# Attention scores in an MLA and mixture-of-experts layer: two of four score tiles of each head as three float32r products, in the order 256, 512, 384, 128 keys

## The chip, the cores and the metric

The kernel runs on one core of a Trainium2 chip. The metric is the device time of one execution in microseconds, as the median of several runs. The engines are TensorE (PE, with its weight loads as PEld), VectorE (DVE), ScalarE (ACT), GpSimd (POOL) and SyncE (SP, which only issues DMAs here).

## The reference, cut to what matters

The layer adds three things for 8 sequences of 512 tokens with 256 features: the input, latent attention of 16 heads on the layer-normed tokens, and a mixture of experts (32 experts, 6 per token, and a shared one). What the change touches is the attention's scores:

```python
scores = jnp.einsum('bhqd,bhkd->bhqk', query, key) * scale
scores = jnp.where(causal[None, None, :, :], scores, -1000000000.0)
attn = jax.nn.softmax(scores, axis=-1)
out = jnp.einsum('bhqk,bhkd->bhqd', attn, value)
...
x = x + _L0_attn_ref(xn, ...) + _L0_ffn_ref(xn, ...)
```

All of it is float32.

## The kernel before

The program has four stages. `project` normalises the tokens, makes the latents, the keys and the routing, and the shared expert. `heads_first` does the attention of batches 0 to 3 while POOL scatters the tokens' rows to the slots of their experts. `experts` runs 224 tiles of 128 rows. `heads_last` does the attention of batches 4 to 7 while POOL gathers the experts' results. The two head stages (functions at lines 905 and 1374) are nearly the same code, and the change is made in both.

In the kernel the up-projections are absorbed, so that a head's query and key have 128 rows (64 latent, 64 rope), and a batch's keys `kt` [128, 512] serve all its heads. A head has four score tiles: query block n of 128 tokens against the first (n+1)*128 keys. A tile is one float32 `pe.matmul` into one of two PSUM banks (`s_ps[k % 2]`, k counts the tiles of a head), and it waits until DVE has read the tile two before it (`max_ready`). DVE's `maxima` adds the mask, writes the negated scores to `prob` and their extreme to `negmax`; ACT's `exps` makes the exponentials and row sums; PE's `turn` transposes the ten 128x128 blocks of the head before into `pt_ps`, ACT and DVE copy them out (`turned`), and every second head `values` multiplies two heads with the values. `piece`, four times a batch, multiplies four pairs of heads with the output weights.

Work is software pipelined by hand. Every engine walks the same steps g (one head each) in its own written order, and each engine runs its list strictly in that order. Queries are made by pairs of heads: in an even step PE makes the next pair's (`queries`: six float32r products, three for the latent rows, three for the rope rows), ACT copies the latent rows to `qt` (`queries_latent`), in the following odd step DVE makes rope (`queries_rope`: a shuffle, two products) and adds the even head's rope rows (`queries_sum(.., 0)`), and in the next even step the odd head's. A product of two float32 operands that are split into a high and a low float32r part is `product3` (line 60): hi*hi, hi*lo, lo*hi, each with its weights loaded. It is used for the queries (lines 113, 1548) and the pieces (1175, 1610), not for the scores.

The order of the tiles is `Q_ORDER = [3, 2, 1, 0]`: 512, 384, 256, 128 keys. In an even step PE's list is: a piece (some steps), tile k=0, the next pair's queries, tile 1, tile 2, turn of the head before, tile 3. In an odd step: tile 0, tile 1, `turn_norms` and `values`, tile 2, turn, tile 3. POOL in `heads_first` does per pair of heads six scatters (L1067), the spread of the inverse row sums (L1077, which `turn_norms` waits for) and `latent_lo` (L1072, after ACT's `latent_hi`); in `heads_last` it only gathers (L1519), and ACT and DVE do the spread and `latent_lo` (L1684, L1777).

Below, "plain pair" is a pair of heads without a piece, "piece pair" one whose even step begins with a piece. Pieces fall into pairs 2, 3, 6 and 7 of a batch, except that the first batch of a stage has none in pairs 2 and 3: 18 plain pairs and 14 piece pairs in each of the two stages.

Of the kernel before, what the change touches and what calls it, by code (L numbers as in the profile page):

```python
# [14 lines left out]
P = 128  # L15
# [19 lines left out]
ZCOLS = 2304  # L35
# [11 lines left out]
Q_ORDER = [3, 2, 1, 0]  # L47
# [70 lines left out]
def attention(nc, ctx, sem, x, wc, wqr, nopeT, dkT, dvT, wo, qscale, kvscale, rope, route_row, tile_no, sgu, sd,  # L118
# [5 lines left out]

    wq_s = [sb("wq_hi", [P, NP_, 2, P], F32R), sb("wq_lo", [P, NP_, 2, P], F32R)]
# [158 lines left out]
    heads_first(nc, ctx, sem, nqt, nkv, x_res, wq_s, wvo_s, kt_s, rope_t, ident, mask, ps,  # L284
# [605 lines left out]
class HeadsDone:  # L890

    def __init__(self, sem):
# [4 lines left out]
        self.q_turned, self.norms_turned, self.norms_copied = sem("q_turned"), sem("norms_turned"), sem("norms_copied")  # L897
        self.s_ready, self.max_ready, self.exp_done = sem("s_ready"), sem("max_ready"), sem("exp_done")
# [6 lines left out]
def heads_first(nc, ctx, sem, nqt, nkv, x_res, wq_s, wvo_s, kt_s, rope_t, ident, mask, ps,  # L905
# [14 lines left out]
    res = sb("f_res", [P, TT, H])  # L920
# [8 lines left out]
    qt = [[room_b.sb(f"f_qt{i}{j}", [P, S]) for j in range(2)] for i in range(2)]  # L929
    negmax = sb("f_negmax", [P, 2, TT])  # L930
# [21 lines left out]
    q_turned, norms_turned, norms_copied = done.q_turned, done.norms_turned, done.norms_copied  # L952
    s_ready, max_ready, exp_done = done.s_ready, done.max_ready, done.exp_done
# [57 lines left out]
    with nc.Block() as block:  # L1011
# [41 lines left out]
        def _(pool):  # L1053
# [15 lines left out]

            def latent_lo(b, q):  # L1070
# [10 lines left out]
            def step(bt, g):  # L1081
# [11 lines left out]
            pool.wait_ge(unit_ready, 1)  # L1093
            pipeline(step)(pool)
# [4 lines left out]
        def _(pe):  # L1099
# [112 lines left out]
        def _(act):  # L1212
# [4 lines left out]

            def exps(b, g, k):
# [918 lines left out]
```

## Time and profile before

| | us |
|---|---|
| three runs | 1381.52, 1383.71, 1385.44; median 1383.71 |
| the profiled execution | 1379.22 |
| its span, first to last instruction | 1377.3 |
| PE busy | 1286.7 (93%) |
| ACT busy | 858.1 (62%) |
| DVE busy | 842.3 (61%) |
| POOL busy | 616.4 (45%) |
| mean granted TensorE clock | 0.983 |

The head stages take about 188 to 605 and 954 to 1377 us of the span. [...] A float32 matmul shows as two records, a float32r one as one.

### The profile page before, as it was taken

The page shows a single profiled execution, that of the slowest core. Times are in us where ns is not written, and L with a number is a line of the kernel's source. Part 1 is how long each engine was busy: PE and PEld are TensorE (multiplying, and loading weights), DVE is VectorE, ACT ScalarE, POOL GpSimd, SP SyncE. Part 2 cuts the span into 40 slices and gives each one's busy share as a digit, 9 for nine tenths or more (in the row PEclk, how much of TensorE's full clock was granted, in tenths as well). Part 3 has the DMA queues.
Part 4 walks back from the last instruction along what each step waited for, and adds up shares of the span by engine and source line. Part 5 has one row for each costly group of instructions (what it writes and reads, how often), then busy time and mean ns, then how long its engine had stood idle before and what let it go on. Part 6 is the DMA issues. An engine that isn't in the chain of part 4 may idle for free. (4 is left out here: it accounts for less than half of the span.)

```text
span 1377.3 us, 24088 instructions
## 1 busy us (share of the span) xinstructions
PE 1286.7 (93%) x7385; PEld 957.9 (70%) x7385; DVE 842.3 (61%) x2695; ACT 858.1 (62%) x2326; POOL 616.4 (45%) x542
## 2 busy tenths in 40 slices
PE   4999759999999999969999999997999999999997
PEld 3666436767777677758788888886667766777765
DVE  4577678777787687723333333333777777777774
ACT  1455427776677577635556666664777777777673
POOL 1111118777775777720000000001888888887820
PEclk8999979999999999999999999998999999999999
DMA  9977663233326432259966666664655665765510
GB/s 343 404 271 276 245 235 120 100 105 112 112 101 254 159 101 88 90 157 328 334 218 195 184 186 186 193 184 125 104 88 90 128 100 87 132 106 89 98 26 31
DMA packets 147281, 223.24 MB, mean 162 GB/s; under 512 B 13847, under 2 KB 128215, under 8 KB 142295
## 3 DMA queue, kind: packets, MB, share of 16 engines
q1 hardware_dynamic: 99350, 157.72, 33.8%
q0 software_dynamic: 36864, 53.50, 18.7%
q10 hardware_dynamic: 10944, 10.49, 2.5%
q8 instruction: 65, 1.06, 0.3%
q14 instruction: 58, 0.47, 0.1%
HBM read 105.27 MB, written 116.39 MB: 161 GB/s over the span
## 5 line engine op out<-in xcount | busy, mean ns | idle before, releaser
L1519 POOL DMA_INDIRECT l_sums<-sorted_y,slot_no x192 | 299.3, 1559 | 421.6 <-DMA l_sums<-base_dram 363.4
L1067 POOL DMA_INDIRECT sorted_x<-f_xn_row,slot_no x192 | 204.8, 1067 | 49.3 <-issue 44.8
L1223 ACT ACTIVATE f_prob<-f_prob,f_negmax 128x512 f32<-128x512 f32 (+3 forms) x256 | 142.6, 558 | 121.1 <-DVE f_negmax L1294 119.9
L2069 DVE SCALAR_TENSOR_TENSOR act_f<-hidden,rows_in,ps 128x96 f32<-128x96 f32 x224 | 70.4, 314 | 229.8 <-ACT hidden L2032 229.6
L1672 ACT ACTIVATE l_prob<-l_prob,l_negmax 128x512 f32<-128x512 f32 (+3 forms) x256 | 141.6, 555 | 104.0 <-DVE l_negmax L1754 102.9
L1994 PE MATMUL ps<-wgu_sb,xt_e 128*128 x896 | 184.6, 329 | 0.5 <-issue 0.3
L1561 PE MATMUL ps<-l_kt,l_qt 128*128 128x512 f32 (+3 forms) x512 | 169.8, 446 | 5.3 <-DVE l_qt L1747 4.8
L1126 PE MATMUL ps<-kt_s,f_qt 128*128 128x512 f32 (+3 forms) x512 | 169.7, 446 | 4.9 <-DVE f_qt L1287 4.3
L1294 DVE CUSTOM_DVE_ANT_0 f_prob<-ps,mask_add 128x512 f32<-128x512 f32 (+3 forms) x256 | 120.6, 486 | 86.2 <-PE ps L1126 85.4
L1754 DVE CUSTOM_DVE_ANT_0 l_prob<-ps,mask_add 128x512 f32<-128x512 f32 (+3 forms) x256 | 120.6, 486 | 83.3 <-PE ps L1561 82.1
L1994 PEld LDWEIGHTS ps<-wgu_sb,xt_e 128*128 128x128 f32 x896 | 140.7, 191 | 2.7 <-issue 2.1
L2012 PE MATMUL ps<-wd_sb,at 96*128 x448 | 140.0, 394 | 1.0 <-issue 0.5
L2040 ACT ACTIVATE rows_out<-ps 128x256 f32<-128x256 f32 x224 | 86.0, 384 | 82.6 <-PE ps L2012 82.6
L1561 PEld LDWEIGHTS ps<-l_kt,l_qt 128*128 128x128 f32 x512 | 82.3, 190 | 42.0 <-DVE l_negmax L1754 13.5
L1126 PEld LDWEIGHTS ps<-kt_s,f_qt 128*128 128x128 f32 x512 | 82.1, 190 | 41.6 <-DVE f_negmax L1294 13.5
L2027 ACT ACTIVATE xt_e<-ps 128x256 f32<-128x256 f32 x224 | 84.6, 378 | 15.4 <-PE ps L1983 15.3
L1983 PE MATMUL ps<-ident,rows_in 128*128 128x128 f32 x448 | 86.6, 274 | 5.3 <-DMA rows_in<-sorted_x 2.5
L2032 ACT ACTIVATE hidden<-ps 128x96 f32<-128x96 f32 x224 | 56.3, 251 | 51.6 <-PE ps L1994 51.6
L1983 PEld LDWEIGHTS ps<-ident,rows_in 128*128 128x128 f32 x448 | 62.7, 141 | 29.7 <-DMA rows_in<-sorted_x 4.1
L1583 PE MATMUL ps<-ident,l_prob 128*128 128x128 f32 x640 | 80.3, 273 | 1.6 <-ACT l_prob L1672 1.6
L1148 PE MATMUL ps<-ident,f_prob 128*128 128x128 f32 x640 | 80.4, 273 | 1.4 <-ACT f_prob L1223 1.4
L1583 PEld LDWEIGHTS ps<-ident,l_prob 128*128 128x128 f32 x640 | 73.8, 140 | 8.1 <-ACT l_pt L1679 1.7
(192 smaller groups left out, 2623.0 us busy)
## 6 DMA issues: line engine op xcount, KB each, us to landing
sorted_x<-zeros SPq DMA_DIRECT2D x14, 2304.0 KB, 10.1
rows_in<-sorted_x SPq DMA_DIRECT2D x112, 288.0 KB, 3.1
sorted_y<-rows_out SPq DMA_DIRECT2D x112, 256.0 KB, 2.1
wgu_sb<-in_wgu SPq DMA_DIRECT2D x16, 384.0 KB, 5.7
x_in<-in_x SPq DMA_DIRECT2D x8, 512.0 KB, 10.4
xn_dram<-xn SPq DMA_DIRECT2D x8, 512.0 KB, 4.1
base_dram<-x_in SPq DMA_DIRECT2D x8, 512.0 KB, 3.0
nqt_dram<-nqt_out SPq DMA_DIRECT2D x8, 512.0 KB, 3.9
```

The source lines that it names most:

```text
L1067: pool.indirect_dma_start(sorted_x, bass.IndirectOffsetOnAxis(ap=slot_no[:, t, k:k + 1], axis=0), xn_row[buf][:], None).then_inc(scattered ...
L1126: mm = pe.matmul(s_ps[k % 2][:, 0:w], qt[g // 2 % 2][g % 2][:, n * P:w], kt_s[:, b, 0:w], start=True, stop=True)
L1223: act.activation(prob[:, i, qt, 0:w], prob[:, i, qt, 0:w], ACT.Exp, bias=negmax[:, i, qt:qt + 1], scale=-1.0, accum_out=rowsum[:, g // 2 % ...
L1294: dve.tensor_tensor_reduce(prob[:, i, qt, 0:w], s_ps[k % 2][:, 0:w], mask[:, S - w:S], -1.0, -MASKED, ALU.add, ALU.min, negmax[:, i, qt:qt ...
L1519: pool.indirect_dma_start(sums[n % NSUM][:, t, :], None, sorted_y, bass.IndirectOffsetOnAxis(ap=slot_no[:, TT * GROUPS[n] + t, k:k + 1], a ...
L1561: mm = pe.matmul(s_ps[k % 2][:, 0:w], qt[g // 2 % 2][g % 2][:, n * P:w], kt[b - HB][:, 0:w], start=True, stop=True)
L1583: mm = pe.transpose(pt_ps[:, at:at + P], prob[:, g % 2, qt_no, kt_no * P:(kt_no + 1) * P], ident[:])
L1672: act.activation(prob[:, i, qt, 0:w], prob[:, i, qt, 0:w], ACT.Exp, bias=negmax[:, i, qt:qt + 1], scale=-1.0, accum_out=rowsum[:, g // 2 % ...
L1754: dve.tensor_tensor_reduce(prob[:, i, qt, 0:w], s_ps[k % 2][:, 0:w], mask[:, S - w:S], -1.0, -MASKED, ALU.add, ALU.min, negmax[:, i, qt:qt ...
L1983: mm = pe.transpose(xt_ps[par][:, kc * P:(kc + 1) * P], rows_in[j // 2 % AHEAD][:, par, kc * P:(kc + 1) * P], ident[:])
L1994: mm = pe.matmul(gu_ps[1 - par], xt[1 - par][:, kc, :], wgu_sb[kc][:, bass.ds(owner, 1), :].rearrange("p a f -> p (a f)"), start=kc == 0, ...
L2012: pe.matmul(y_ps[1 - par], at[1 - par][:], wd_sb[:, bass.ds(owner, 1), :].rearrange("p a h -> p (a h)"), start=True, stop=True)\
```

## The change

The tiles' order becomes 256, 512, 384, 128 keys. The tiles with 512 and 384 keys become `product3` of query and key parts; those with 256 and 128 stay one float32 matmul. For this ACT copies query blocks 2 and 3 of every head to float32r (`queries_hi`, 128x256) and DVE subtracts that from the original (`queries_lo`, 128x256); the keys are split once per batch (`keys_hi` on ACT, `keys_lo` on POOL, 128x512), for the next batch in step 8. Tile k=1 waits for `q_lo`, and in a batch's first head for `k_lo`. DVE's shuffle of the next pair's rope rows moves to the end of the even step, and the even head's `queries_sum` to right behind `queries_rope`, ahead of the maxima of tile 2. `ZCOLS`, the width of the tile of zeros from which `sorted_x` is filled, is halved (the same bytes in descriptors of half the size), and `res` is allocated in another place. The core of the diff, where it is the same for both head stages as in the first:

```diff
-ZCOLS = 2304
+ZCOLS = 1152
...
-Q_ORDER = [3, 2, 1, 0]
+Q_ORDER = [1, 3, 2, 0]
+FIRST_SPLIT = 2
...
+    q_s = [[sb(f"f_q_{part}{i}", [P, S - FIRST_SPLIT * P], F32R) for i in range(2)] for part in ("hi", "lo")]
+    k_s = [[sb(f"f_k_{part}{i}", [P, S], F32R) for i in range(2)] for part in ("hi", "lo")]
...
+            def keys_lo(b):
+                pool.wait_ge(k_hi, b + 1)
+                pool.tensor_tensor(k_s[1][b % 2][:], kt_s[:, b, :], k_s[0][b % 2][:].bitcast(F32), ALU.subtract)\
+                    .then_inc(k_lo, 1)
...
                 if g < NH:
                     scatter(TILES * bt.now + p, par)
+                if g == NH // 2 and bt.following is not None:
+                    keys_lo(bt.following)
...
+                if k == 1:
+                    pe.wait_ge(q_lo, NH * b + g + 1)
+                    if g == 0:
+                        pe.wait_ge(k_lo, b + 1)
...
-                mm = pe.matmul(s_ps[k % 2][:, 0:w], qt[g // 2 % 2][g % 2][:, n * P:w], kt_s[:, b, 0:w], start=True, stop=True)
+                if n >= FIRST_SPLIT:
+                    rows = slice((n - FIRST_SPLIT) * P, (n - FIRST_SPLIT + 1) * P)
+                    mm = product3(pe, s_ps[k % 2][:, 0:w], [q[g % 2][:, rows] for q in q_s],
+                                  [part[b % 2][:, 0:w] for part in k_s], True, True)
+                else:
+                    mm = pe.matmul(s_ps[k % 2][:, 0:w], qt[g // 2 % 2][g % 2][:, n * P:w], kt_s[:, b, 0:w], start=True, stop=True)
...
+            def queries_hi(b, h):
+                act.wait_ge(q_turned, NH * b + h + 1)
+                act.wait_ge(q_abs, NH * b + h + 1)
+                act.activation(q_s[0][h % 2][:], qt[h // 2 % 2][h % 2][:, FIRST_SPLIT * P:S], ACT.Copy).then_inc(q_hi, 1)
+
+            def keys_hi(b):
+                act.activation(k_s[0][b % 2][:], kt_s[:, b, :], ACT.Copy).then_inc(k_hi, 1)
...
                 if g < NH:
                     exps(bt.now, g, 0)
+                if g < NH and par == 0:
+                    queries_hi(bt.now, g + 1)
                 if nxt and par == 0:
                     queries_latent(*nxt)
...
                     latent_hi(b, h // 2)
+                if nxt and par == 1:
+                    queries_hi(nxt[0], 2 * nxt[1])
                 if g < NH:
                     exps(bt.now, g, 2)
+                if g == NH // 2 and bt.following is not None:
+                    keys_hi(bt.following)
...
+            def queries_lo(b, h):
+                dve.wait_ge(q_hi, NH * b + h + 1)
+                dve.tensor_tensor(q_s[1][h % 2][:], qt[h // 2 % 2][h % 2][:, FIRST_SPLIT * P:S],
+                                  q_s[0][h % 2][:].bitcast(F32), ALU.subtract).then_inc(q_lo, 1)
...
                 if nxt and par == 1:
                     queries_rope(*nxt)
+                    queries_sum(*nxt, 0)
                 if now:
                     maxima(bt.now, g, 2)
                 if nxt and par == 1:
-                    queries_sum(*nxt, 0)
+                    queries_lo(nxt[0], 2 * nxt[1])
+                if now and par == 0:
+                    queries_lo(bt.now, g + 1)
...
                 if par == 0 and bt.back(g, 1):
                     turned(*bt.back(g, 1))
+                if nxt and par == 0:
+                    queries_swap(*nxt)
```

## Rows read from the trace of the kernel before

**Rows 1.** Busy time by stretch: us, PE, PEld, DVE, ACT, POOL; clock, DMA share, GB/s.

```profile
188.00:605.00 417.00, 402.78 (x2368) 286.09 (x2368) 300.34 (x848) 277.08 (x705) 291.83 (x320) 0.99 0.37 127
954.00:1377.00 423.00, 402.65 (x2368) 286.77 (x2368) 301.13 (x848) 299.78 (x737) 299.30 (x192) 0.99 0.52 90
```

**Rows 2.** Timeline of PE, one plain pair of `heads_last`: start us, us, line, tile.

```profile
1108.55 1.24 PE L1561 MATMUL ps<-l_kt,l_qt 128*128 128x384 f32 x4
1109.62 1.25 PE L1583 MATMUL ps<-ident,l_prob 128*128 128x128 f32 x10
1110.71 1.89 PE L1561 MATMUL ps<-l_kt,l_qt 128*128 128x128 f32 x6
1112.44 0.60 PE L1569 MATMUL ps<-ident,l_spread 128*128 128x128 f32 x4
1112.97 2.37 PE L1598 MATMUL ps<-l_pt,l_nkv 128*64 128x512 f32 x16
...
1118.64 0.39 PE L65 MATMUL ps<-l_nqt,l_wq_lo_h 128*128 128x512 f32 x1
...
1119.55 1.24 PE L1561 MATMUL ps<-l_kt,l_qt 128*128 128x384 f32 x4
```

**Rows 3.** Timeline of PE in windows that part the third of these groups.

```profile
1110.93 1.02 PE L1561 MATMUL ps<-l_kt,l_qt 128*128 128x512 f32 x2
1111.80 0.81 PE L1561 MATMUL ps<-l_kt,l_qt 128*128 128x384 f32 x2
```

**Rows 4.** Timeline of PE in a piece: products of 256 columns.

```profile
1079.06 0.28 PE L63 MATMUL ps<-l_wvo_hi_h,l_lat_hi 128*128 128x256 f32 x1
...
1081.46 0.28 PE L65 MATMUL ps<-l_wvo_hi_h,l_lat_lo 128*128 128x256 f32 x1
```

**Rows 5.** Timelines around waits of score tiles: DVE, PE, PEld, and PE at the stage's start.

```profile
1116.47 0.68 DVE L1747 TENSOR_TENSOR l_qt<-l_qa,l_qb 64x512 f32<-64x512 f32 x1
...
1117.21 1.12 PE L1561 MATMUL ps<-l_kt,l_qt 128*128 128x512 f32 x2
...
1111.49 0.50 PEld L1561 LDWEIGHTS ps<-l_kt,l_qt 128*128 128x128 f32 x2 [0.36 <-DVE l_negmax L1754]
...
972.28 1.13 PE L1561 MATMUL ps<-l_kt,l_qt 128*128 128x512 f32 x2 [1.51 <-DVE l_qt L1747]
```

**Rows 6.** Timeline of ACT in the same plain pair.

```profile
1111.82 0.81 ACT L1679 ACTIVATE l_pt<-ps 128x768 f32<-128x768 f32 x1
...
1116.48 0.51 ACT L1672 ACTIVATE l_prob<-l_prob,l_negmax 128x256 f32<-128x256 f32 x1 [1.17 <-DVE l_negmax L1754]
...
1119.11 0.72 ACT L1672 ACTIVATE l_prob<-l_prob,l_negmax 128x512 f32<-128x512 f32 x1 [0.39 <-DVE l_negmax L1754]
```

**Rows 7.** Groups by line and form: count, busy us, mean ns, idle before.

```profile
L627 ACT ACTIVATE nkv_out<-kp 128x256 f32<-128x256 f32 x8 | 3.3, 409 | 0.0
L1240 ACT ACTIVATE f_lat_hi<-f_lat 128x512 fp32r<-128x512 f32 x32 | 19.7, 616 | 2.0 <-DVE f_lat L1312 2.0
L697 DVE TENSOR_TENSOR kp<-tkv,kvs_bc 128x256 f32<-128x256 f32 x8 | 3.3, 418 | 0.0
```

**Rows 8.** Timeline of POOL, one plain pair of `heads_first`.

```profile
236.05 1.27 POOL L1072 TENSOR_TENSOR f_lat_lo<-f_lat,f_lat_hi 128x512 fp32r<-128x512 f32 x1 [0.35 <-ACT f_lat_hi L1240]
237.48 1.37 POOL L1067 DMA_INDIRECT sorted_x<-f_xn_row,slot_no  x1 [0.15 <-issue]
239.15 0.96 POOL L1067 DMA_INDIRECT sorted_x<-f_xn_row,slot_no  x1 [0.30 <-issue]
...
241.54 1.03 POOL L1077 TENSOR_TENSOR f_spread<-f_rinv,f_one 128x512 f32<-128x512 f32 x1
```

**Rows 9.** Timelines of DVE and PE beside it.

```profile
237.30 0.68 DVE L1287 TENSOR_TENSOR f_qt<-f_qa,f_qb 64x512 f32<-64x512 f32 x1
...
244.30 0.60 PE L1134 MATMUL ps<-ident,f_spread 128*128 128x128 f32 x4
```

**Rows 10.** Waits of PE: us in total, times, longest.

```profile
PE ps L63 <- DVE l_lat_lo L1777: 7.5, 8, 2.3
```

More of the change, by code:

```diff
@@ L952, in heads_first @@
     q_turned, norms_turned, norms_copied = done.q_turned, done.norms_turned, done.norms_copied
+    q_hi, q_lo, k_hi, k_lo = done.q_hi, done.q_lo, done.k_hi, done.k_lo
     s_ready, max_ready, exp_done = done.s_ready, done.max_ready, done.exp_done
@@ L1268, in step @@
                     exps(bt.now, g, 3)
+            keys_hi(0)
             queries_latent(0, 0)
+            queries_hi(0, 0)
             pipeline(step)(act)
@@ L1393, in heads_last @@
     qt = [[room.sb(f"l_qt{i}{j}", [P, S]) for j in range(2)] for i in range(2)]
+    q_s = [[sb(f"l_q_{part}{i}", [P, S - FIRST_SPLIT * P], F32R) for i in range(2)] for part in ("hi", "lo")]
+    k_s = [[sb(f"l_k_{part}{i}", [P, S], F32R) for i in range(2)] for part in ("hi", "lo")]
     negmax = sb("l_negmax", [P, 2, TT])
@@ L1527, in step @@
                         gather(n, m)
+                if g == NH // 2 and bt.following is not None:
+                    keys_lo(bt.following)
+            keys_lo(HB)
             pipeline(step)(pool)
@@ L1560, in scores @@
                 w = (n + 1) * P
-                mm = pe.matmul(s_ps[k % 2][:, 0:w], qt[g // 2 % 2][g % 2][:, n * P:w], kt[b - HB][:, 0:w], start=True, stop=True)
+                if n >= FIRST_SPLIT:
+                    rows = slice((n - FIRST_SPLIT) * P, (n - FIRST_SPLIT + 1) * P)
+                    mm = product3(pe, s_ps[k % 2][:, 0:w], [q[g % 2][:, rows] for q in q_s],
+                                  [part[b % 2][:, 0:w] for part in k_s], True, True)
+                else:
+                    mm = pe.matmul(s_ps[k % 2][:, 0:w], qt[g // 2 % 2][g % 2][:, n * P:w], kt[b - HB][:, 0:w], start=True, stop=True)
                 mm.then_inc(s_ready, 1)
@@ L1665, in queries_latent, with queries_hi, keys_hi @@
                     act.activation(qt[p % 2][i][0:KVR, :], q_ps[0][i * KVR:(i + 1) * KVR, :], ACT.Copy).then_inc(q_abs, 1)
+            def queries_hi(b, h):
+                act.wait_ge(q_turned, NH * b + h + 1)
+                act.wait_ge(q_abs, NH * b + h + 1)
+                act.activation(q_s[0][h % 2][:], qt[h // 2 % 2][h % 2][:, FIRST_SPLIT * P:S], ACT.Copy).then_inc(q_hi, 1)
+            def keys_hi(b):
+                act.activation(k_s[0][b % 2][:], kt[b - HB][:], ACT.Copy).then_inc(k_hi, 1)
             def exps(b, g, k):
@@ L1708, in step @@
                     exps(bt.now, g, 0)
+                if g < NH and par == 0:
+                    queries_hi(bt.now, g + 1)
                 if nxt and par == 0:
@@ L1721, in step @@
                     latent_hi(b, h // 2)
+                if nxt and par == 1:
+                    queries_hi(nxt[0], 2 * nxt[1])
                 if g < NH:
                     exps(bt.now, g, 2)
+                if g == NH // 2 and bt.following is not None:
+                    keys_hi(bt.following)
                 if bt.back(g, 1):
@@ L1729, in _ @@
             load_base(0)
+            act.wait_ge(last.loaded, 16 * last.LOADS)
+            keys_hi(HB)
             queries_latent(HB, 0)
+            queries_hi(HB, 0)
             pipeline(step)(act)
@@ L1824, in step @@
                 if nxt and par == 1:
-                    queries_sum(*nxt, 0)
+                    queries_lo(nxt[0], 2 * nxt[1])
+                if now and par == 0:
+                    queries_lo(bt.now, g + 1)
                 if par == 1 and bt.back(g, 5):
@@ L1832, in step @@
                     turned(*bt.back(g, 1))
+                if nxt and par == 0:
+                    queries_swap(*nxt)
             dve.wait_ge(last.loaded, 16 * last.LOADS)
+            queries_swap(HB, 0)
             queries_rope(HB, 0)
             queries_sum(HB, 0, 0)
+            queries_lo(HB, 0)
             pipeline(step)(dve)
```

30 lines of the change are left out of this document (25 added, 5 removed).

## The prediction

> **What bounds the kernel now.** I read the page first: TensorE is busy for 93% of the span, but matmul records overlap, so that alone decides nothing. The busy times by stretch come next [rows 1]: in each head stage PE is busy for 95% or more, DVE, ACT and POOL for 66 to 72%. Then the timeline of one pair of heads [rows 2]. The reader is to see that PE's groups follow each other without a gap worth the name and that the pattern repeats: the same 384-key group starts at 1108.55 and at 1119.55, so a plain pair takes 11.0 us. The other engines' timelines [rows 6, 8, 9] show idle time that ends with a result of PE. So PE's stream sets the pace of a pair, and the question is whether the next-slower loop lies below the new PE time.
>
> What PE's pieces cost, from distances between starts: a float32 tile of 512 keys 0.87 (1110.93 to 1111.80), of 384 keys 0.64 (to 1112.44) [rows 2, 3], of 128 keys 0.22 (1110.71 to 1110.93), of 256 keys 0.43 (1108.55 to 1109.62 less 0.64). A float32r product of 512 columns 0.23 (1118.64 to 1119.55 is four of them) [rows 2]; of 256 columns 0.12 (20 steps from 1079.06 to 1081.46) [rows 4]; 384 columns lie between, 0.175.
>
> **PE's part of the change.** Tile 512: 3 x 0.23 = 0.69 for 0.87; tile 384: 3 x 0.175 = 0.525 for 0.64. That saves 0.18 + 0.115 = 0.295 a head, 0.59 a pair. The third weight load is inside the 0.23, since those rows load weights for each product too.
>
> Two short stops change places. Now the 512 tile of a new pair waits for the even head's rope rows: DVE's sum runs from 1116.47 to 1117.15, PE starts at 1117.21 [rows 5], some 0.2 with the exposed weight load. With the sum moved ahead of a maximum, it is done over a microsecond before PE comes: -0.2. But an odd head's tile 1 must wait until DVE has read the even head's last tile. That release comes 0.78 after that tile's start (1110.71 to 1111.49 [rows 2, 5]); today a 512 tile streams for 0.87 between them and hides it, then a 256 tile of 0.43, after the 0.22 of the last tile itself: 0.78 - 0.65 = 0.13, plus 0.1 of exposed weight load: +0.2. Net, PE's plain pair falls from 11.0 to 10.45, by 0.57. If that were all: 64 pairs x 0.57 = 36.5 us.
>
> **New work elsewhere.** Per pair: two `queries_hi` on ACT and two `queries_lo` on DVE, 128x256. The nearest rows are 0.41 (ACT) and 0.42 (DVE) [rows 7]; bounds 0.3 and 0.62 (the 128x512 copy in the same rows). DVE gets 64 x 0.42 = 27 us in each stage: (301 + 27) of some 410, 80% [rows 1], off the path as long as its waits fit. `queries_lo` stands ahead of the maximum of tile 3, the one PE now waits for; DVE has the time between the maximum of the 384 tile and the last tile, during which PE turns ten blocks (1.09, 1109.62 to 1110.71 [rows 2]). So 0.42 fits with about 0.3 to spare. Tile 1 waits for `queries_lo`, which ends before that maximum: no wait of its own. The shuffle is only moved, to where DVE otherwise waits.
>
> **ACT's loop in `heads_last`.** ACT's list is in order: exponentials of tile 2 of the odd head, copy of the turned blocks, ..., copy of the other head's (1111.82 to 1112.63), which `values` waits for; then PE's values, the odd head's tile 2, its maximum, and its exponentials again. In this circle there is slack today: ACT stands 0.39 before 1119.11, and `values` starts at 1112.97, 0.34 after the copy's end [rows 2, 6]. So the circle is 11.0 - 0.73 = 10.27 long. The change adds to it one `queries_hi` (0.41), tile 2 at 384 keys for 256 in PE's stream (0.525 for 0.43, +0.1) and in the maximum (+0.1), and 128 more columns among the exponentials (512 against 256 keys is 0.72 against 0.51 [rows 6], so +0.1): 10.27 + 0.71 = 10.98. That is above PE's 10.45 and as good as today's 11.0. So plain pairs of `heads_last` gain about 0.05, not 0.57. In piece pairs PE spends 24 products of 0.12, 2.9, on the piece [rows 4], ACT catches up, and the whole 0.57 is gained. In `heads_first` ACT copies less and has no spread to do: its circle is over 0.9 shorter and does not bind.
>
> **POOL in `heads_first`.** POOL waits only 0.35 for ACT in a plain pair of 11.0 [rows 8]: its own work is 10.65, already more than PE's new 10.45. And it gets slower. A scatter that runs into DVE's sum at 237.30 takes 1.37 where the next takes 0.96 [rows 8, 9]: two SBUF inputs on DVE cost POOL 0.41. `queries_lo` is such an instruction, twice a pair; it adds between 0 and 0.82, and I take 0.25, since not each falls on a scatter's start. POOL's pair is then 10.9. The Trainium skill (SBUF — State Buffer, "Who interferes with whom") says that a DVE instruction with two SBUF inputs contends with a GpSimd instruction that reads SBUF, and that the one that came second is blocked for the whole instruction; by that each `queries_lo` could cost POOL its full length, and the first rival below is the result. The trace agrees as far as these two scatters show.
>
> What saves most of it is that POOL's spread runs ahead: it ends at 242.57, and PE turns it at 244.30 [rows 8, 9], 1.7 early; the shorter pair and later exponentials leave about 0.6. Two plain pairs in a row then lose 2 x 0.45 - 0.6, about 0.3; a piece pair repairs it. In the stage's first batch POOL starts late, behind the zeros' landing, and never gets ahead, so its six plain pairs gain 0.1 each. `keys_lo` on POOL (1.27, as the same form in rows 8) comes in step 8, between plain pairs, for three batches: 0 to 3.8 lost, I take 3.0.
>
> **The rest.** `keys_hi` on ACT, 0.62 [rows 7], lengthens the circle of a plain pair in `heads_last` three times: +1.9; in `heads_first` it is hidden by ACT's slack. PE waits 7.5 us in eight pieces for `latent_lo` on DVE [rows 10]; a 128x256 instruction takes the place of a longer one (0.69 for the sum) ahead of it: -1.5. At the start of `heads_last` PE stands 1.51 for the second pair's rope rows [rows 5], which now come earlier: -1.0; in `heads_first` POOL's late start takes that back. Zeros in descriptors of half the size move the same bytes: 0, bounds -2 to +2, because the last fills release POOL. In `heads_last` POOL's gathers run ahead and have time to wait for `keys_hi`.
>
> **Sum.** `heads_first`: 14 piece pairs x 0.57 = 8.0; 12 plain pairs x 0.57 less six times 0.3 = 5.0; the first batch's six 0.6; `keys_lo` -3.0: 10.6 gained. `heads_last`: 14 x 0.57 = 8.0; 18 x 0.05 = 0.9; -1.9; +1.5; +1.0: 9.5 gained. Together 20: the profiled execution's 1379.2 becomes 1359. That execution lies 4.5 below the runs' median, so the median goes from 1383.7 to about 1364. A measurement of this kernel can tell about 0.3%, 4 us, from no change.
>
> **Rivals.**
>
> *POOL is blocked in full.* Each `queries_lo` costs POOL 0.41: its plain pair is 10.65 + 0.82 = 11.5, above today's 11.0, and PE waits for the spread. `heads_first` then loses 18 x 0.5 = 9 and up to 3.8 for `keys_lo`, and gains 8 in piece pairs: 5 lost against 9.5 gained behind, about 1379. For it speaks the 1.37; against it that only one of the two scatters shown is hit. With some more lag in piece pairs, 1382. Chance 0.15.
>
> *All of PE's saving arrives.* ACT's new copy costs 0.3 and overlaps, POOL's lead holds: 64 x 0.57 plus 2 for the waits, 1345. Against it are two circles that I find at 10.9 and 10.98, for it that each is known to 0.3 only. Chance 0.17.
>
> *Slower: DVE comes late to the even head's last tile.* PE has no slack there any more: each 0.1 that DVE is later than the 0.3 to spare costs 64 x 0.1 = 6.4 us, in piece pairs too. It needs `queries_lo` held up behind `queries_hi`, which stands on ACT between the first exponentials and two latent copies and needs DVE's own sum first: a circle over two engines. From 0.6 late the gain is gone; at 0.9 late it is 64 x 0.6 = 38 lost against 20, about 1402. Against it: ACT would have that copy done some 1.5 us before DVE comes to it. Chance 0.13.
>
> My forecast has 0.55, with a range of its own of 1355 to 1373. The range over all goes from the full saving (1345) to the blocked POOL (1382); beyond lie most of the third rival and the edge of the second. Faster: 0.55 + 0.17 and a third of the first rival, 0.77; same 0.11; slower 0.12.
>
> **What the profile after would show.** Right: the product lines' records for 512 score columns 0.23 apart; plain pairs of `heads_first` 10.5 to 10.9 long, of `heads_last` about 10.95; PE waits at `values` for ACT's copy of the turned blocks (`heads_last`) and at `turn_norms` for POOL's spread (`heads_first`), neither of note today; POOL's wait for `latent_hi` gone in plain pairs. Wrong: if plain pairs of `heads_last` are near 10.5, ACT's circle was sized too long; if scatters take 1.37 on the whole, or pairs of `heads_first` exceed 11.0, the first rival holds; if PE's idle time sits ahead of tile 1 with DVE as the releaser, the third does. If score products are more than 0.25 apart, PE's saving itself was wrong.

## The result, and the profile after

| kernel | median | runs |
|---|---|---|
| before, run beside it | 1384.36 us (1381.52 to 1386.39) | 7 |
| changed | 1375.63 us (1370.40 to 1378.09) | 7 |

The ratio is 0.9936, 95% interval 0.9917 to 0.9954: faster by 8.7 us, where 20 were forecast. The profiled execution has a span of 1370.8 against 1377.3.

The busy time of the two head stages in the kernel after, in the columns of [rows 1]:

```profile
190.63:609.30 418.67, 395.27 (x2495) 307.12 (x2496) 339.04 (x912) 300.90 (x773) 293.89 (x325) 0.97 0.37 127
958.34:1370.80 412.46, 391.99 (x2496) 307.99 (x2496) 318.43 (x912) 320.18 (x805) 313.22 (x196) 0.98 0.54 92
```

PE's busy time fell in both stages, from 402.8 to 395.3 and from 402.7 to 392.0 [rows 1]. But `heads_first` now begins 2.7 us later and is no shorter than before, while `heads_last` is. DVE has the same 912 instructions in both, and needs 339 us for those of `heads_first`, 318 for the others.

The records of neighbouring matmuls overlap: below, a product of 512 columns is 0.40 long, and the next one starts 0.23 after it. So times of PE are read from start to start.

First blocks of `turn_norms`. The first two rows are a piece pair, the second of its two, in `heads_first` before; then come, after the change, the same pair, the two plain pairs behind it, and a plain pair of `heads_last`:

```profile
269.02 0.27 PE L1134 MATMUL ps<-ident,f_spread 128*128 128x128 f32 x1
282.72 0.27 PE L1134 MATMUL ps<-ident,f_spread 128*128 128x128 f32 x1
...
272.44 0.27 PE L1158 MATMUL ps<-ident,f_spread 128*128 128x128 f32 x1
285.84 0.27 PE L1158 MATMUL ps<-ident,f_spread 128*128 128x128 f32 x1
296.48 0.27 PE L1158 MATMUL ps<-ident,f_spread 128*128 128x128 f32 x1
307.41 0.27 PE L1158 MATMUL ps<-ident,f_spread 128*128 128x128 f32 x1
...
1052.35 0.27 PE L1649 MATMUL ps<-ident,l_spread 128*128 128x128 f32 x1
1062.90 0.27 PE L1649 MATMUL ps<-ident,l_spread 128*128 128x128 f32 x1
```

Plain pairs were 11.03 in both stages. They are 10.64 and 10.93 in `heads_first`, 10.55 in `heads_last`. The piece pair went from 13.70 to 13.40. From the first to the last such block, `heads_first` went from 380.6 to 379.2 us, `heads_last` from 381.5 to 370.6; the first block of all comes 3.3 later (211.2 to 214.5). Added up: +3.3 - 1.4 - 10.9 = -9.0. The stretch between the two stages is 1.0 longer and the end behind the last block 1.5, so the spans of the two profiled executions differ by 6.5; the medians of the runs differ by 8.7.

Where `heads_first` loses: PE, DVE and POOL after, the end of an even step.

```profile
303.78 0.34 PE L64 MATMUL ps<-f_k_hi,f_q_hi 128*128 128x384 f32 x1
303.96 0.34 PE L65 MATMUL ps<-f_k_lo,f_q_hi 128*128 128x384 f32 x1
...
305.41 0.82 PE L1150 MATMUL ps<-kt_s,f_qt 128*128 128x128 f32 x4
306.64 0.47 PE L64 MATMUL ps<-f_k_hi,f_q_hi 128*128 128x512 f32 x1 [0.41 <-DVE f_negmax L1345]
306.95 0.40 PE L65 MATMUL ps<-f_k_lo,f_q_hi 128*128 128x512 f32 x1
307.18 0.40 PE L66 MATMUL ps<-f_k_hi,f_q_lo 128*128 128x512 f32 x1
...
305.21 1.07 DVE L1337 TENSOR_TENSOR f_q_lo<-f_qt,f_q_hi 128x256 fp32r<-128x256 f32 x1
306.21 0.28 DVE L1345 CUSTOM_DVE_ANT_0 f_prob<-ps,mask_add 128x128 f32<-128x128 f32 x1
...
304.95 1.05 POOL L1088 TENSOR_TENSOR f_spread<-f_rinv,f_one 128x512 f32<-128x512 f32 x1
305.95 0.44 POOL L1067 TENSOR_TENSOR f_xn_row<-comb,f_one 128x32 f32<-128x32 f32 x1
```

`queries_lo` takes 1.07 instead of 0.42, from 305.21 until 0.28 after POOL's spread has ended at 306.00. The maximum of the even head's last tile follows it, and PE stands 0.41 for that maximum ahead of the odd head's 512-key tile. The groups of the two stages say that this is no single case (count, busy us, mean ns):

```profile
L1337 DVE TENSOR_TENSOR f_q_lo<-f_qt,f_q_hi 128x256 fp32r<-128x256 f32 x64 | 50.1, 782 | 0.5 <-ACT f_q_hi L1246 0.5
L1854 DVE TENSOR_TENSOR l_q_lo<-l_qt,l_q_hi 128x256 fp32r<-128x256 f32 x64 | 26.9, 421 | 0.5 <-ACT l_q_hi L1751 0.5
...
L1072 POOL DMA_INDIRECT sorted_x<-f_xn_row,slot_no x192 | 198.2, 1032 | 49.2 <-issue 44.5
L1083 POOL TENSOR_TENSOR f_lat_lo<-f_lat,f_lat_hi 128x512 fp32r<-128x512 f32 x32 | 41.0, 1282 | 45.8 <-ACT f_lat_hi L1274 45.6
```

The same instruction needs 782 ns beside POOL's two-input work and 421 in `heads_last`, where POOL mostly gathers. POOL's own large ones are not lengthened: `latent_lo` takes 1.28 and took 1.27 [rows 8]. Only the small instruction behind the spread is: 0.44 at 305.95, while `queries_lo` still runs, and 0.35 on the mean for 0.26 before.

PE's waits after, in `heads_first` and then in `heads_last` (us in total, times, longest), as in [rows 10]:

```profile
PE ps L64 <- DVE f_negmax L1345: 6.3, 10, 2.3
PE ps L1158 <- POOL f_spread L1088: 5.4, 3, 3.3
...
PE ps L64 <- DVE l_lat_lo L1885: 4.9, 8, 2.3
PE ps L1678 <- ACT l_pt L1769: 1.9, 4, 0.5
```

PE waits for ACT's copy at `values` in four pairs of `heads_last` only, 1.9 us in all: ACT's loop doesn't bind there as forecast.

Not every loss of `heads_first` is of this kind. By kinds of pairs, 13 plain pairs gained 3.7 us and 13 piece pairs 2.8; two pairs with `keys_lo` (12.17 each) lost 2.3, and two successive pairs near 450 us lost 2.8. Of these two, POOL, PE and then the columns of [rows 1]:

```profile
447.95 0.24 POOL L1067 TENSOR_TENSOR f_xn_row<-comb,f_one 128x32 f32<-128x32 f32 x1 [5.95 <-DMA f_xn_row<-xn_dram]
...
459.68 1.09 PE L1158 MATMUL ps<-ident,f_spread 128*128 128x128 f32 x4 [3.32 <-POOL f_spread L1088]
460.69 4.09 PE L1187 MATMUL ps<-f_pt,f_nkv 128*64 128x512 f32 x16
...
457.40:464.20 6.80, 4.52 (x16) 2.00 (x18) 3.34 (x5) 2.31 (x6) 5.85 (x7) 0.50 0.28 102
```

POOL stood 5.95 for a row of tokens, so the spread came late and PE stood 3.32 for it. In this idle time TensorE's granted clock fell to 0.50, which is 1.2 of 2.4 GHz, and stayed there for 6.8 us; the sixteen products with the values took 4.09 instead of 2.37 [rows 2]. The kernel before has the same stop, shorter: 4.96 and 2.47, and 3.4 us at the low clock. The two pairs were 13.67 and 15.40, where their like took 11.03 and 13.70, and became 16.25 and 15.62, where their like take 12.17 and 13.62.

### The profile page after: what moved, and what is told of

Its sections match the earlier page's. It is cut to its first block and busy times, and to the rows that moved or that the text cites. A ratio compares the mean times of both kernels' runs of the same rounds, so it can differ in the third digit from the quotient of the medians.

```text
span 1370.8 us, 25128 instructions
## 1 busy us (share of the span) xinstructions
PE 1268.6 (93%) x7640; PEld 999.6 (73%) x7641; DVE 898.7 (66%) x2823; ACT 902.1 (66%) x2462; POOL 631.3 (46%) x550
## 5 line engine op out<-in xcount | busy, mean ns | idle before, releaser
L1580 POOL DMA_INDIRECT l_sums<-sorted_y,slot_no x192 | 308.1, 1605 | 59.3 <-issue 57.6
L1072 POOL DMA_INDIRECT sorted_x<-f_xn_row,slot_no x192 | 198.2, 1032 | 49.2 <-issue 44.5
L1257 ACT ACTIVATE f_prob<-f_prob,f_negmax 128x256 f32<-128x256 f32 (+3 forms) x256 | 142.7, 558 | 84.1 <-DVE f_negmax L1345 82.0
L1762 ACT ACTIVATE l_prob<-l_prob,l_negmax 128x256 f32<-128x256 f32 (+3 forms) x256 | 141.6, 554 | 62.1 <-DVE l_negmax L1862 60.7
L1587 POOL TENSOR_TENSOR l_k_lo<-l_kt,l_k_hi 128x512 fp32r<-128x512 f32 x4 | 5.1, 1273 | 368.7 <-ACT l_k_hi L1755 368.7
L1862 DVE CUSTOM_DVE_ANT_0 l_prob<-ps,mask_add 128x256 f32<-128x256 f32 (+3 forms) x256 | 119.9, 486 | 51.4 <-PE ps L66 37.6
L1345 DVE CUSTOM_DVE_ANT_0 f_prob<-ps,mask_add 128x256 f32<-128x256 f32 (+3 forms) x256 | 117.7, 482 | 45.5 <-PE ps L66 40.5
L1187 PE MATMUL ps<-f_pt,f_nkv 128*64 128x256 f32 (+3 forms) x512 | 79.0, 452 | 0.0
L1678 PE MATMUL ps<-l_pt,l_nkv 128*64 128x256 f32 (+3 forms) x512 | 76.0, 439 | 2.3 <-ACT l_pt L1769 1.9
L2127 PEld LDWEIGHTS ps<-wd_sb,at 96*128 96x128 f32 x448 | 67.5, 191 | 14.3 <-issue 3.6
```

The source lines that it names most:

```text
L1072: pool.indirect_dma_start(sorted_x, bass.IndirectOffsetOnAxis(ap=slot_no[:, t, k:k + 1], axis=0), xn_row[buf][:], None).then_inc(scattered ...
L1257: act.activation(prob[:, i, qt, 0:w], prob[:, i, qt, 0:w], ACT.Exp, bias=negmax[:, i, qt:qt + 1], scale=-1.0, accum_out=rowsum[:, g // 2 % ...
L1345: dve.tensor_tensor_reduce(prob[:, i, qt, 0:w], s_ps[k % 2][:, 0:w], mask[:, S - w:S], -1.0, -MASKED, ALU.add, ALU.min, negmax[:, i, qt:qt ...
L1580: pool.indirect_dma_start(sums[n % NSUM][:, t, :], None, sorted_y, bass.IndirectOffsetOnAxis(ap=slot_no[:, TT * GROUPS[n] + t, k:k + 1], a ...
L1678: mm = pe.matmul(o_ps[par * KVR:(par + 1) * KVR, kt * P:S], nkv[half][:, kt, :], pt[:, par, PT_AT[kt]:PT_AT[kt] + w], start=kt == 0, stop= ...
L1762: act.activation(prob[:, i, qt, 0:w], prob[:, i, qt, 0:w], ACT.Exp, bias=negmax[:, i, qt:qt + 1], scale=-1.0, accum_out=rowsum[:, g // 2 % ...
```

## The experiments

My theory from these rows: POOL's spread and `latent_lo`, each with two SBUF inputs, hold DVE's `queries_lo` up, and a late DVE eats the gain of `heads_first`. Rivals: the scatters do it; POOL's own loop is the bound; the tile order is at fault. Sixteen kernels ran. Lengths of a stage are from the first to the last first block of `turn_norms`, each in one profiled execution. The kernel before, run beside each of them, had medians of 1382 to 1386.

| run | median us | ratio to before, 95% | heads_first | heads_last | mean `queries_lo`, first / last, ns |
|---|---|---|---|---|---|
| before | | | 380.6 | 381.5 | |
| changed | 1375.63 | 0.9936 (0.9917 to 0.9954) | 379.2 | 370.6 | 782 / 421 |
| last_only | 1372.07 | 0.9917 (0.9898 to 0.9935) | 379.8 | 370.6 | none / 420 |
| first_only | 1387.81 | 1.0019 (1.0005 to 1.0033) | 378.8 | 381.5 | 782 / none |
| zeros_half | 1387.05 | 1.0024 (1.0011 to 1.0037) | 381.9 | 381.5 | |
| inverses_later | 1393.54 | 1.0067 (1.0046 to 1.0087) | 397.5 | 370.6 | 1028 / 421 |
| spread_on_act | 1368.28 | 0.9891 (0.9872 to 0.9910) | 373.3 | 370.7 | 546 / 421 |
| shared_as_last | 1365.74 | 0.9871 (0.9849 to 0.9894) | 370.1 | 370.6 | 424 / 421 |
| before_shared | 1383.94 | 0.9993 (0.9979 to 1.0008) | 381.5 | 381.7 | |
| first_keys_dve | 1371.73 | 0.9918 (0.9897 to 0.9938) | 376.7 | 370.6 | 735 / 421 |
| last_spread_pool | 1389.80 | 1.0042 (1.0028 to 1.0055) | 379.4 | 383.3 | 788 / 591 |
| last_qhi_twice | 1382.18 | 0.9991 (0.9979 to 1.0003) | 379.3 | 376.7 | 804 / 421 |
| keys_odd | 1365.60 | 0.9864 (0.9841 to 0.9886) | 370.3 | 371.5 | 425 / 422 |
| keys_pool | 1363.93 | 0.9860 (0.9835 to 0.9885) | 370.0 | 369.4 | 433 / 429 |
| zeros_half_two | 1390.80 | 1.0036 (1.0023 to 1.0050) | 381.9 | 381.6 | |
| keys_pool_two | 1365.56 | 0.9854 (0.9832 to 0.9875) | 370.1 | 369.3 | 432 / 428 |
| zeros_half_late | 1382.36 | 1.0000 (0.9986 to 1.0015) | 381.9 | 381.6 | |
| keys_pool_late | 1360.95 | 0.9845 (0.9826 to 0.9865) | 369.9 | 369.4 | 424 / 429 |

**Which stage gains.** `last_only` has the change in `heads_last` alone, with the tile order and the zeros of before elsewhere; `first_only` has it in `heads_first` alone, with the zeros that belong to it.

```diff
+Q_ORDER_FIRST = [3, 2, 1, 0]      # last_only: heads_first of before
+Q_ORDER_LAST = [3, 2, 1, 0]       # first_only: heads_last of before
```

> The change in heads_last alone (heads_first, its tile order and the zeros as before). If the whole gain comes from heads_last, as the two traces read: front and heads_first last as long as before (first query product at about 188, heads_first 416.5), heads_last 408; the run is 10 us faster than before, near 1374, at least as fast as the whole change. If heads_first's part of the change does gain its share, as the prediction had it (10.6), this kernel is slower than the whole change by that much: 1380 or more against its 1375.

> The change in heads_first alone, zeros of half the width with it, heads_last as before. By the two traces, heads_first's part gains next to nothing and the zeros cost 2 to 3 us: 0 to 3 us slower than before, 1384 to 1387, plain pairs of heads_first 10.65 and 10.92, pairs with keys_lo 12.2. By the prediction's sum it would gain 10.6: 1373.

Both came as the traces read: one stage alone is as fast as the whole change, the other alone is 0.2% slower than before. `heads_first` has 1 to 2 us of its own, and the zeros take more.

**Moving the spread in time.** `inverses_later` makes the reciprocal, which releases the spread, behind `queries_lo`.

```diff
                 if now and par == 0:
                     queries_lo(bt.now, g + 1)
+                if par == 0 and bt.back(g, 2):
+                    b, h = bt.back(g, 2)
+                    inverses(b, h // 2)
...
-                if bt.back(g, 2):             # in between(), ahead of the 512-key maximum
-                    b, h = bt.back(g, 2)
-                    inverses(b, h // 2)
```

> The whole change, with DVE's reciprocal in heads_first moved from ahead of the 512-key maximum to behind queries_lo of the even step, so that POOL's spread, which waits for it, starts behind queries_lo and not under it. Theory (POOL's two-input instructions hold queries_lo up, so that DVE comes late to the even head's last tile): the mean of queries_lo falls from 0.78 to about 0.55, because the half beside latent_lo stays; PE's wait of 0.41 ahead of the odd head's 512-key tile goes; plain pairs from 10.64 and 10.92 to about 10.5, heads_first 5 to 9 us shorter, the run near 1368. Rival (POOL's own loop sets the pace of heads_first): the spread comes later, PE waits for it at turn_norms, plain pairs stay at 10.6 to 10.9 or grow, the run 1375 or more. Rival (the scatters hold queries_lo up): its mean stays near 0.78.

The even step's 32 `queries_lo` went to 0.42, as expected, but the run was slower than before: I had not asked what a later spread does to POOL's next work. The odd step of the same pair, POOL and then DVE of that run:

```profile
303.77 1.31 POOL L1083 TENSOR_TENSOR f_lat_lo<-f_lat,f_lat_hi 128x512 fp32r<-128x512 f32 x1
...
303.40 1.96 DVE L1337 TENSOR_TENSOR f_q_lo<-f_qt,f_q_hi 128x256 fp32r<-128x256 f32 x1
305.29 0.68 DVE L1355 COPY f_pt<-ps 128x512 f32<-128x512 f32 x1
```

POOL's list is in order, so `latent_lo` came later too and fell on the start of the odd step's `queries_lo`, which then took 1.96 and held up DVE's copy of the turned blocks; plain pairs became 11.2 and 11.55. The expected number was wrong; that a held `queries_lo` lengthens the pairs is confirmed with the other sign: of the 18.3 us that the stage grew, 6.9 are in the plain pairs and 6.4 in the first piece pairs.

**Taking the work off POOL.** `spread_on_act` moves the spread alone; `shared_as_last` moves the spread to ACT and `latent_lo` to DVE and lets ACT copy all of the even head's turned blocks, as `heads_last` has it. The scatters stay.

```diff
-                    spread_inverses(b, h // 2)      # POOL, even step
...
-                    latent_lo(b, h // 2)            # POOL, odd step
...
+                    spread_inverses(b, h // 2)      # ACT, behind exps(bt.now, g, 1)
...
+                    latent_lo(b, h // 2)            # DVE, ahead of maxima(bt.now, g, 3)
```

> The whole change, with the spread of heads_first alone moved from POOL to ACT; latent_lo and keys_lo stay on POOL. Theory now (a DVE instruction with two SBUF inputs is held while POOL runs one of its own, and the spread under the even step's queries_lo is what makes PE wait 0.41 at the odd head's 512-key tile): queries_lo of the even step takes 0.42, that beside latent_lo still 0.6 to 0.9, plain pairs of heads_first 10.55, the run near 1368. Rival (latent_lo under the odd step's queries_lo is what costs, as the moved reciprocal suggests with 1.77 for each): plain pairs stay at 10.65 or above, the run 1373 or more. A run at 1366, as with all jobs shared out, would say that latent_lo's place is without effect.

> The whole change, with heads_first's small jobs shared out as heads_last has them: the spread on ACT, latent_lo on DVE, and of the turned blocks ACT copies all 1280 columns of the even head; POOL keeps the scatters, their two small instructions and keys_lo. Theory (the spread and latent_lo on POOL hold queries_lo up): queries_lo takes 0.42 to 0.47, save in the pairs with keys_lo, plain pairs go to 10.55 as in heads_last, heads_first from 418.7 to about 409, the run near 1366. Rival (the scatters hold it up): queries_lo stays at 0.7 or more and the stage gets no shorter. Rival (the tile order with its late maximum is at fault, not POOL): plain pairs stay at 10.6 to 10.9.

With all three moved, the group and two starts of a pair of `heads_first`:

```profile
L1328 DVE TENSOR_TENSOR f_q_lo<-f_qt,f_q_hi 128x256 fp32r<-128x256 f32 x64 | 27.2, 424 | 0.5 <-ACT f_q_hi L1229 0.5
...
284.14 0.27 PE L1141 MATMUL ps<-ident,f_spread 128*128 128x128 f32 x1
294.71 0.27 PE L1141 MATMUL ps<-ident,f_spread 128*128 128x128 f32 x1
```

`queries_lo` is back at 424 ns with every scatter in place, and plain pairs are 10.57. So neither the scatters nor the tile order makes them longer. The spread alone gives plain pairs of 10.57 too.

The stage is 9.2 us shorter than in the changed kernel, but the hold is only a part of that. Plain pairs give 1.8 and the two pairs with `keys_lo` 2.2 (11.09 for 12.17). The two pairs near 450 us give 6.7: no spread of POOL is left for PE to wait for, and the granted clock from 445 to 478 us is 1.00 (0.90 in the changed kernel). The end of the stage, where PE had waited 1.4 for the spread, gives 1.3. First piece pairs lose 2.8 (14.08 for 13.62). Of the spread's 6.0, plain pairs have 2.2 and first piece pairs 0.9, the two pairs near 450 us 1.4 and the end 1.6. What the sharing does by itself shows the control, the kernel before with the same jobs moved:

> A control: the kernel before, with nothing of the change, but with heads_first's spread on ACT, latent_lo on DVE and the turned blocks shared out as in heads_last. If the 10 us that the shared jobs gave the whole change came from freeing queries_lo, which this kernel doesn't have: no gain; plain pairs stay 11.03, the first piece pair of each two goes from 13.70 to 14.68 as heads_last has it (7 times, 6.9 us lost), the pairs in which POOL waits for a row gain 3: 3 us slower, near 1387. If the sharing is a gain of its own whatever the scores do: 5 to 10 us faster, 1374 to 1379.

No change of the time, though as a sum: six first piece pairs went from 13.70 to 14.65 (5.7 lost), two pairs in which POOL had waited for a row won 3.4 and the end of the stage 1.4. Plain pairs stayed at 11.03, so what they gain under the change is `queries_lo`'s. But 4.8 us in the two pairs near 450 us and at the end come from the sharing without any `queries_lo`.

**The mirror image.** `last_spread_pool` gives `heads_last` the spread on POOL, as `heads_first` had it.

> The mirror image: the whole change, with the spread of heads_last moved from ACT to POOL, among its gathers. Theory (POOL's two-input instructions hold queries_lo): queries_lo of heads_last, 0.42 today, takes about 1.0 in the even step, its mean 0.6 to 0.75; DVE comes late to the even head's last tile, plain pairs of heads_last go from 10.55 to 10.65 or more, the run is 2 to 8 us slower than the whole change (1375), though ACT has 0.6 less to do in each pair. Rival (ACT's loop is what sets heads_last): with 0.6 less on ACT plain pairs stay at 10.55 or fall to 10.45, the pairs with keys_hi go from 11.09 to 10.6, the run 2 us faster.

```profile
L1859 DVE TENSOR_TENSOR l_q_lo<-l_qt,l_q_hi 128x256 fp32r<-128x256 f32 x64 | 37.8, 591 | 0.5 <-ACT l_q_hi L1765 0.5
...
1057.85 0.27 PE L1663 MATMUL ps<-ident,l_spread 128*128 128x128 f32 x1
1068.75 0.27 PE L1663 MATMUL ps<-ident,l_spread 128*128 128x128 f32 x1
1079.79 0.30 PE L1663 MATMUL ps<-ident,l_spread 128*128 128x128 f32 x1 [0.35 <-POOL l_spread L1587]
```

The mean rose to 591, plain pairs to 10.90 and 11.04: one small job on the wrong engine takes back all that `heads_last` had gained. In the pairs of 10.90 PE stands 0.44 for a late maximum ahead of the odd head's 512-key tile, which is the hold of `heads_first` again. But the loss (14 us against the changed kernel) is above the 2 to 8 expected, and most of it is another wait: PE stands for the spread itself ten times, 8.7 us in all, 0.35 of it in the last row, since the gathers stand ahead of the spread on POOL. The spread also takes 1.6 there and not 1.05, with DVE idle too; no run shows why.

**`keys_lo`.** POOL and DVE of the changed kernel where it is made:

```profile
250.11 1.30 POOL L1078 TENSOR_TENSOR f_k_lo<-kt_s,f_k_hi 128x512 fp32r<-128x512 f32 x1
251.35 1.30 POOL L1083 TENSOR_TENSOR f_lat_lo<-f_lat,f_lat_hi 128x512 fp32r<-128x512 f32 x1
...
250.80 2.15 DVE L1337 TENSOR_TENSOR f_q_lo<-f_qt,f_q_hi 128x256 fp32r<-128x256 f32 x1
```

Two POOL instructions in a row hold `queries_lo` for 2.15 (3.05 in one case). `first_keys_dve` makes it on DVE:

```diff
                 if nxt and par == 0:
                     queries_swap(*nxt)
+                if g == NH // 2 and bt.following is not None:
+                    keys_lo(bt.following)
```

> The whole change, with keys_lo of heads_first on DVE (behind the shuffle of the same step) and not on POOL; spread and latent_lo stay on POOL. Theory (keys_lo, 1.28 on POOL, stands ahead of latent_lo there, and queries_lo is held under both, 2.1 and 3.1 us): the longest queries_lo falls to 1.1, the pairs with keys_lo go from 12.17 to 11.0 to 11.4, three of them, the run 3 to 5 us faster than the whole change, near 1372. Rival (those pairs are long from keys_hi on ACT): they stay above 11.9, the time at 1375.

These pairs went from 12.17 to 11.25, the stage to 376.7: 2.6 us, 1.8 in these two pairs and 1.0 in the two near 450 us. The intervals of the two runs' ratios overlap, so the gain is read from the trace.

**ACT's loop in `heads_last`.** `last_qhi_twice` makes `queries_hi` a second time, into a spare tile.

> The whole change, with ACT's copy queries_hi of heads_last made a second time into a spare tile: 0.3 to 0.4 more on ACT for each head. By the prediction (ACT's loop binds in heads_last) every plain pair grows by the whole of one such copy, 10.55 to 10.85 or 10.95, 18 of them: the run 5 to 7 us slower than the whole change. If ACT's loop lies 0.1 below PE's pair, as the keys_hi pairs suggest (0.62 more on ACT, 0.52 more in the pair): 10.75 to 10.85, 4 to 5 us. If ACT's loop has more than 0.4 of slack: 10.55 as before and no change of the time.

```profile
1057.56 0.27 PE L1650 MATMUL ps<-ident,l_spread 128*128 128x128 f32 x1
1068.17 0.27 PE L1650 MATMUL ps<-ident,l_spread 128*128 128x128 f32 x1
1079.04 0.27 PE L1650 MATMUL ps<-ident,l_spread 128*128 128x128 f32 x1
```

The first plain pair after a piece is 10.61, the second 10.87, first piece pairs 14.4 for 14.1; 6.0 us in all. More on ACT binds. If one copy of each pair lies in the loop, as the prediction has it, the loop without the second copy is about 0.3 shorter than 10.87: as long as PE's 10.55, and not 10.98.

**Cheaper places for the keys' parts**, both on top of `shared_as_last`: `keys_odd` makes them a step later, `keys_pool` makes `keys_hi` on POOL.

```diff
+                pool.tensor_copy(k_s[0][b % 2][:], kt_s[:, b, :]).then_inc(k_hi, 1)   # keys_pool; ACT no more
```

> The version with heads_first's jobs shared out as in heads_last, and in both stages keys_hi (and keys_lo behind it) one step later, ahead of the odd head's third exponentials, where ACT waits 0.23 and 0.51 in a plain pair. If ACT's waits there are free: the six pairs of 11.09 fall to 10.6, 3 us, the run near 1363 against 1366. If the odd head's third exponentials are on the path: those pairs stay near 11.05 and the time is that of the version with shared jobs, 1366.

> The version with heads_first's jobs shared out as in heads_last, and keys_hi of the following batches on POOL right ahead of keys_lo, in both stages, so that ACT makes it for the first batch of a stage alone. If ACT's 0.62 is what makes those pairs 11.09: they fall to 10.6, six of them, the run 3 us faster than with the jobs shared out, near 1363. If POOL's two instructions in a row hold queries_lo there: it takes 1.5 to 2.5 in those pairs, and they stay at 11.0 or more, 1366 or above.

`keys_odd` only moved the loss: of the six pairs of 11.09 two grew to 11.25 and 11.4, four fell to between 10.6 and 10.9, and the piece pair behind grew from 14.08 to up to 14.5. `keys_pool` shortened `heads_last` by 1.2 and `heads_first` by nothing; its time doesn't stand apart from that of `shared_as_last`.

**The zeros.** `zeros_half` is the kernel before with `ZCOLS = 1152`, and with `res` in its new place.

> The kernel before with zeros of half the width, and nothing else. If the 2.7 us that the front gained in length come from the smaller descriptors: 2 to 3 us slower, first query product near 190.5. If they are another execution's chance or come from elsewhere: within 1 us of before, first query product within 1 us of 187.9.

SP's issue of the first four fills and DVE's first work in the block behind it, before and then in this run:

```profile
20.34 3.76 SPq L201 DMA_DIRECT2D sorted_x<-zeros  x4
...
26.09 0.07 DVE L741 MEMSET score<- 128x8 f32 x1 [0.35 <-PEq L178]
```

```profile
20.26 9.47 SPq L202 DMA_DIRECT2D sorted_x<-zeros  x4
...
30.46 0.07 DVE L742 MEMSET score<- 128x8 f32 x1 [4.77 <-PEq L179]
```

The bytes are the same and their landing no slower (9.9 us for 10.1), but SP needs 5.7 us more to issue the four, and the next block begins 4.4 later. To test that, two of the four were issued later: with the sixth and seventh batch of the projection in the two runs named "two", with the seventh and eighth in those named "late".

```diff
-                for i in range(EARLY):
+                for i in range(2):
                     sp.dma_start(zero_part[i], ...)
...
+                if i in (6, 7):                       # body(i); (5, 6) in the first try
+                    sp.dma_start(zero_part[i - 4], ...)
```

> The kernel before with zeros of half the width, of whose first four fills two are issued later (behind the sixth and the seventh batch of the projection, one each). SP took 9.47 us to issue the four at half the width and 3.76 at the whole, and the next block, DVE's and PE's work in it too, begins when SP is done. Theory (the issue by SP is what the zeros cost): the two take under 2 us, DVE's first work of the next block comes near 26 again instead of 30.5, and the run is within 1.5 us of before, 1384 against the 1387.5 of half-width zeros alone. Rival (the transfers themselves are slower in small pieces and hold the loads up): the time stays at 1387.

> The fastest version so far (jobs shared out as in heads_last, keys_hi on POOL) with the same two fills issued later. If SP's issue is what the front lost, 2 to 4 us faster than without it: 1360 to 1362, against 1364. If not: 1364.

> The kernel before with zeros of half the width and two of the first four fills moved to behind the last load of tokens (with the seventh and eighth batch of the projection). When one of them stood ahead of a load, DVE waited 8.6 us for that load, and the time won at the start was lost again. If SP's issue of the first four fills is the cost of the half width: DVE's first work of the next block near 27 and the heads' first query product 1 to 2 us earlier than with half-width zeros alone, the run at 1384 to 1386. If the bytes, wherever they are put, or the smaller pieces cost the time: 1387 or more.

> The fastest version (jobs shared out as in heads_last, keys_hi on POOL) with the two fills moved in the same way. If SP's issue is the cost: 1361 to 1363, against 1364. If the fills cost the same at any place: 1364 or more.

The first try gained nothing: 1390.80 on the kernel before (ratio 1.0036, slower), and 1365.56 on top of `keys_pool`. One fill stood ahead of a load of tokens, and the wait that came of it is in the list of `zeros_half_two`:

```profile
DVE stats L645 <- DMA x_in<-in_x: 9.9, 4, 8.6
```

Behind the last load, no cost is left to see (ratio 1.0000, known to 0.15%, 2 us), and the block begins as early as before:

```profile
26.49 0.07 DVE L745 MEMSET score<- 128x8 f32 x1 [0.35 <-PEq L179]
```

Whole-width zeros with the same two fills issued later were not run; that the moved fills win nothing by themselves is read from the start of the block, 26.49 for 26.09, alone. `keys_pool_late`, all of it together, has the lowest time: 1360.95 us, 1.55% under before, where the change as made has 0.64%. Its interval overlaps with those of the four other versions with shared jobs.

## Why the forecast was too large

**PE's part held in plain pairs, a little smaller.** Products of 512 columns are 0.23 apart, of 384 columns 0.18, as forecast. A plain pair without waits is 10.55 and not 10.45: the first product of a 512-key tile stands 0.31 ahead of the second (306.64 to 306.95), 0.08 above the price that I took for it.

**The step that failed, and cost most: "the whole 0.57 is gained" in piece pairs.** The sum has 28 of them, 16 of its 20 us. But 0.2 of the 0.57 is the stop of the new pair's 512-key tile at the rope rows, and a pair that begins with a piece has no such stop: in the kernel before, the tile of the second piece pair shown above starts 0.12 behind the piece's last product, which is the distance of two products:

```profile
276.44 0.28 PE L65 MATMUL ps<-wvo_hi,f_lat_lo 128*128 128x256 f32 x1
276.56 0.59 PE L1126 MATMUL ps<-kt_s,f_qt 128*128 128x512 f32 x1
```

What is left, less the 0.08, is 0.3, and 0.30 is measured: 13.70 to 13.40 in every second piece pair of `heads_first`, with `queries_lo` held or free (`shared_as_last`), and 13.69 to 13.43 in `heads_last`. All told, piece pairs gained 2.8 in `heads_first`, without the one near 450 us, and 5.8 in `heads_last`, of which 2.6 is the shorter wait for `latent_lo` that the sum has apart: 6.0 where it has 16.

**The second step that failed: `queries_lo` on DVE in `heads_first`.** I priced it at 0.42 "with about 0.3 to spare", and took POOL for the one that pays when it meets DVE, from two scatters [rows 8, 9]. It was the reverse: POOL's scatters did not grow (1032 ns on the mean, 1067 before), PE waited for POOL's spread in three places only, DVE's instruction went to 782, and holds of 0.5 to 0.65 used up the 0.3. Plain pairs are 10.64 and 10.93 where 10.57 was to be had, and pairs with `keys_lo` 12.17 for 11.09. With the piece pairs, and the two pairs near 450 us that lost 2.8 and stand in no term, the 10.6 forecast for `heads_first` were 1.4. Of the rivals, the one with DVE late at the even head's last tile had the place right (PE ahead of the odd head's 512-key tile, 0.41), and the cause wrong: not a circle with ACT, but POOL. The one in which POOL is blocked had the contention right and its victim wrong.

What the Trainium skill (SBUF — State Buffer, "Who interferes with whom") says of it is that a DVE instruction with two SBUF inputs contends with a GpSimd instruction that reads SBUF, that the shared ports are an exclusive lock, and that issue order decides who blocks. I had used it for one side only. Where the spread is ahead (304.95 against 305.21), the trace agrees; the run with the later spread doesn't quite, since there DVE's record begins 0.37 before POOL's and DVE is still the one that waits.

**`heads_last` came out near the forecast by luck, 10.9 where 8.5 of the 9.5 lie behind the first block.** Plain pairs, those with `keys_hi` among them, gained 5.3 where the sum has -1.0, 0.46 for a plain one instead of 0.05; piece pairs gained 3.2 of 8.0. PE's wait for `latent_lo` fell from 7.5 to 4.9 (1.5 forecast, 2.6 measured). The mis-sized term of the plain pairs is the 0.71 that was added to ACT's circle. From the odd head's third exponentials to the end of the 768-column copy it was 1116.48 to 1123.65 before (the copy of [rows 6] plus a pair), 0.39 of it idle: 6.78. After:

```profile
1067.18 0.62 ACT L1762 ACTIVATE l_prob<-l_prob,l_negmax 128x384 f32<-128x384 f32 x1 [0.51 <-DVE l_negmax L1862]
...
1069.79 0.41 ACT L1751 ACTIVATE l_q_hi<-l_qt 128x256 fp32r<-128x256 f32 x1
1070.10 1.20 ACT L1745 ACTIVATE l_qt<-ps 64x512 f32<-64x512 f32 x2
...
1073.14 0.82 ACT L1769 ACTIVATE l_pt<-ps 128x768 f32<-128x768 f32 x1
```

1067.18 to 1073.96 is 6.78 again. The new copy takes 0.31 from start to start, not the 0.41 of its own length, and the exponentials and latent copies around it stand closer than before. Why they do is not settled.

**Small terms.** `keys_lo` was 3.0; taking it off POOL gave 2.6, but as the end of a hold of DVE and not of POOL's own delay. The zeros were put at 0 because the bytes are the same; alone they cost 3.3, with SP's longer issue in front of the next block, which I had not priced.

## What to carry to other kernels

A saving that is the end of a stop counts only where the stop stands, so look for it in each kind of pair before multiplying. When an instruction with two SBUF inputs is added to DVE, look for POOL's own such instructions in the same steps, and give DVE their whole length as a possible wait wherever something counts on DVE's slack; here, moving the POOL job to another engine gained 6.0 and moving it in time lost 18.3 in the stage, because the next POOL instruction moved with it. Halving a tile that a DMA repeats doubles its pieces, so price the issue by the queue's engine, and see what begins only when that engine is done. And size a loop of one engine by distances between starts, with all of its idle time found, not by adding lengths of instructions.

## What the hardware showed unexpectedly

- DVE's two-input subtraction of 0.42 us took 1.96 beside one POOL subtraction of 1.31 whose record began 0.37 after its own, and 2.15 to 3.05 beside two in a row; these POOL instructions kept their length. POOL's records are rough, so how the two starts really lay is open.
- Scatters did not hold it: 424 ns on the mean with 192 of them in the stage (`shared_as_last`).
- Four transfers of the same size, from a source tile of half the width, took SP 9.47 us to issue and not 3.76, while their landing times stayed.
